# An attention and gated-recurrence kernel on eight cores: filler products left out of two of its pipeline's steps

## The diff under test

The bound from which on each `A(i)` and `scores_of(i)` is preceded by a filler product is raised from step 4 to step 6. Steps 4 and 5 thus lose 13 products each, of 384 columns; step 6 and the last step keep theirs. Nothing else is changed, and no result depends on these products.

```diff
                 def A(i):
-                    if s >= 4:
+                    if s >= 6:
                         keep_clock_late(384)
                     if has(s + 2):
                         if s < 0:
...
                 def scores_of(i):
-                    if s >= 4:
+                    if s >= 6:
                         keep_clock_late(384)
                     if has(s):
                         scores(s, i)
```

## The program it belongs to

```python
h = _layernorm(x) * (1 + ca) + sa
# attention: causal, 16 heads of 8, keys and values from c_kv = h @ W_dkv.T
attn = einsum('bhql,bkl->bhqk', q_lat, c_kv) / sqrt(hs)
attn = softmax(where(causal, attn, -inf))
y = einsum('bhql,hld->bqhd', einsum('bhqk,bkl->bhql', attn, c_kv), v_eff)
x = x + ga * y
h = _layernorm(x) * (1 + cb) + sb
# over the leading axis (8 steps), x being h here:
def step(c, xt):
    ft = sigmoid(xt @ wf.T + c @ uf.T + bf)
    it = sigmoid(xt @ wi.T + c @ ui.T + bi)
    gt = tanh(xt @ wc.T + c @ uc.T + bc)
    return ft * c + it * gt
x = x + gb * tanh(h @ wo.T + c_final @ uo.T + bo)
```

## The kernel as it stood

| | before |
|---|---|
| median of 3 runs, us | 142.1 (141.94 to 142.37) |
| the profiled execution's own time, us | 142.78 |
| its span on the slowest core, us | 140.9 |
| spans of the eight cores, us | 137.4 to 140.9 |
| mean granted TensorE clock of the cores | 0.906 to 0.959 |
| TensorE matmul busy | 119.8 us (85%) |
| TensorE weight load busy | 93.6 us (66%) |
| VectorE busy | 84.4 us (60%) |
| ScalarE busy | 60.8 us (43%) |
| GpSimd busy | 50.0 us (35%) |
| share of the chain that ended last | TensorE 63%, VectorE 21%, DMA 5% |

### Profiler output for the unedited kernel

How to read it: one execution, slowest core, us unless ns; L and a number is a source line. 1 busy time by engine, 2 the same in 40 slices (tenths; PEclk the granted TensorE clock), 3 DMA queues, 4 the chain that set the end, 5 groups by cost and what they waited for, 6 DMA issues and landing times.

```text
span 140.9 us, 3274 instructions; the slowest of 8 cores (137.4 to 140.9 us)
## 1 busy us (share of the span) xinstructions
PE 119.8 (85%) x1212; PEld 93.6 (66%) x1212; DVE 84.4 (60%) x337; ACT 60.8 (43%) x132; POOL 50.0 (35%) x47
## 2 busy tenths in 40 slices
PE   7569886899687998998996799999899979897880
PEld 2147463777455685796795499688687869785640
DVE  6638459229797878946948653959836260637023
ACT  2101344143237487568465374543455554520121
POOL 8491553945828383943850600500100010001000
PEclk9999999869999999996899599999999999999855
DMA  4994049838785662846342703450000000000002
GB/s 99 192 320 154 2 155 205 277 125 208 231 214 203 166 182 103 184 155 137 88 147 65 167 27 128 122 111 0 1 6 0 12 0 0 5 0 0 5 0 77
DMA packets 8145, 15.04 MB, mean 107 GB/s; under 512 B 896, under 2 KB 1600, under 8 KB 8128
## 3 DMA queue, kind: packets, MB, share of 16 engines
q1 hardware_dynamic: 7552, 13.27, 34.2%
q10 hardware_dynamic: 576, 1.55, 4.2%
HBM read 10.30 MB, written 4.46 MB: 105 GB/s over the span
## 4 chain that ended last, share of the span: by engine, by line
PE 63%; DVE 21%; DMA 5%; issue 4%; ACT 4%; POOL 0%; SPq 0%; DVEq 0%
PE psM L750 20%; PE psB L750 14%; PE psA L750 10%; PE psY L750 8%; DMA W<-w 5%; DVE psA L548 4%; PE psG L897 3%; PE psG L750 3%; PE psM L760 3%; DVE Qn L537 2%; ACT Qn L373 2%; DVE gsign L635 1%; ACT hT L351 1%; DVE uu L609 1%; DVE stat L520 1%
## 5 line engine op out<-in xcount | busy, mean ns | idle before, releaser
L548 DVE CUSTOM_DVE_ANT_0 psA<-psA,causal_a 128x256 f32<-128x256 f32 x64 | 35.6, 566 | 15.8 <-PE psA L750 15.4
L391 ACT ACTIVATE P<-psB 128x512 f32<-128x512 f32 x40 | 23.8, 597 | 20.6 <-PE psB L750 20.6
L750 PE MATMUL psA<-Kst,Qst 96*128 96x256 f32 x64 | 26.7, 446 | 5.7 <-DVE bm L548 5.7
L750 PE MATMUL psB<-Qst,Kst 98*128 98x256 f32 (+3 forms) x128 | 25.3, 311 | 0.0
L750 PEld LDWEIGHTS psB<-Qst,Kst 98*128 98x128 f32 x128 | 19.3, 197 | 3.1 <-issue 2.5
L294 POOL TENSOR_TENSOR Qst<-Qn,W 96x1024 fp32r<-96x1024 f32 x8 | 15.1, 1890 | 11.0 <-PE psB L750 9.1
L750 PEld LDWEIGHTS psA<-Kst,Qst 96*128 96x128 f32 x64 | 12.7, 204 | 8.8 <-DVE bm L548 8.0
L302 POOL TENSOR_TENSOR rstd<-varp,expo 128x1 f32<-128x1 f32 (+1 forms) x5 | 2.8, 567 | 42.0 <-DVE varp L594 42.0
L272 POOL TENSOR_TENSOR rstd<-varp,expo 128x4 f32<-128x4 f32 x8 | 8.1, 1012 | 19.2 <-DVE varp L527 19.1
L750 PE MATMUL psM<-share 128*128 128x384 bf16 (+2 forms) x46 | 13.9, 330 | 0.0
L750 PE MATMUL psY<-share 128*128 128x256 bf16 (+1 forms) x38 | 11.5, 378 | 1.0 <-POOL share L267 1.0
(11 more groups left out here) (132 smaller groups left out, 195.0 us busy)
## 6 DMA issues: line engine op xcount, KB each, us to landing
Kst<-scratch SPq DMA_DIRECT2D x24, 256.0 KB, 4.5
scratch<-Kn SPq DMA_DIRECT2D x8, 512.0 KB, 3.6
X<-xk SPq DMA_DIRECT2D x8, 256.0 KB, 5.0
W<-w ACTq DMA_DIRECT2D x1, 768.0 KB, 10.6
W<-w ACTq DMA_DIRECT2D x1, 384.0 KB, 6.3
XO<-xo SPq DMA_DIRECT2D x1, 256.0 KB, 5.5
out<-XO SPq DMA_DIRECT2D x2, 128.0 KB, 1.8
W<-w ACTq DMA_DIRECT2D x1, 199.0 KB, 4.4
```

Of the source, the lines that this page charges most:

```text
L391: act.activation(P[b % 2][:, i], psB[:, (B_ITEMS * b + i) % 2], ACT.Exp, scale=SCALE)\
L548: dve.tensor_tensor_reduce(o, o, causal_a[:, 512 - n:512], 1.0, LOWEST, ALU.add, ALU.max, bm[:, b % 2, i:i + 1]).then_inc(S["a_reduced"], 1)
L750: return pe.matmul(o, l, r, start=start, stop=stop)
```

## Measured

The kernel now needs 1.2% more time.

The changed kernel took 143.95 us (median of 6 runs, 143.55 to 144.29), the kernel before beside it 142.22 us. The ratio is 1.0119, with a 95% interval of 1.0068 to 1.0169: 1.7 us slower. Run again later, beside the last of the experiments, it had a ratio of 1.0110 (1.0032 to 1.0188). Some executions of a kernel on all eight cores run in a slower state, and the ratios and intervals leave those out.

The account below looks back on a forecast made before the run. The prediction took TensorE to set the pace where the change acts. From 142.1 us, 2.1 us of queue time saved and 1.2 us of clock loss added gave about 141.2 us, range 139.4 to 143.5.

Parts of the forecast that it names:

- Sixteen of the 26 stand in the chain, 0.16 us each, and about 2.1 us comes off the path: Steps 4 and 5: six and ten fillers in the chain of waits, 16 x 0.165 = 2.6 us, less 0.5 us.
- The 0.5 us set aside for new waits: Steps 4 and 5: an estimated 0.5 us off the saving, for places where VectorE's reductions become the last to arrive.
- The ten others fill a gap that exists anyway: Around 90 us and from 96.7 to 99.6 us: VectorE holds TensorE up, so fillers there fill an existing gap.
- 0.7 of a fall, 1.2 us, from TensorE's mean share of about 80%: Steps 4 and 5 without fillers: TensorE near 80% busy; a clock fall costs up to 1.7 us, 0.7 counted, 1.2 us.
- The strongest way to the other side: one fall in each step, 143.4 us: Steps 4 and 5, core ending last: one clock fall each, 3.4 us against 2.1 us saved; slower given 0.35.
- The rest moves forward with TensorE's queue: Step 6 and the last step with its serial tail start from TensorE's queue and move forward, about -2.1 us.

Follow-up runs that it names:

- the last of the experiments: Three fillers of 512 columns added in the last step's late idle spot of the kernel before, all its fillers kept; 143.02 us against 142.68 us, ratio 0.9996.

## Afterwards

### Why the prediction was wrong

The prediction said 141.2 us with 0.53 for faster; the kernel took 143.95 us, 1.2% above before and outside the range of 139.4 to 143.5 us.

**The main cause.** The filler products kept TensorE's clock up. Without them its queue has thin spots in which it waits for VectorE, and after them the granted clock often falls to 1.2 GHz, for 3.4 us at a time and on some cores for nearly 7 us. The slowest cores of the changed kernel had three such falls: two in steps 4 and 5, near 91 and 101 us, and one in the last step near 125 us. In steps 4 and 5 two falls stand against the saving: cores of the changed kernel with no fall there took 26.86 us from step 3's products of probabilities and values to step 6's, cores with both 29.77 us, the kernel before 28.54 us. So the removal saves 1.68 us, the two falls cost 2.91 us (1.46 each), and 1.24 us is lost. The third added 0.5 us to the slowest core's end (16.86 against 16.36 us). Together this is 1.74 us. The medians differ by 1.7 us, the spans of the two profiled executions only by 1.0 us, as the changed kernel's slowest core was 0.74 us earlier ahead of the change; so the match is partly luck. In a second profile of the changed kernel the slowest core lost 1.23 us in steps 4 and 5 and 0.31 us at the end.

Two further kernels part the queue from the clock. Sixteen of the 26 fillers stood in the chain of waits: with these alone left out the kernel was 1.0% faster (ratio 0.9904), with no fall in steps 4 and 5 on any core. The other ten stood where TensorE waits for VectorE: with these alone left out it was 1.85% slower (1.0185), the queue saved nothing, and its slowest core had both falls in steps 4 and 5 and none near 125 us. That settles the cause in steps 4 and 5: it is the clock after the thin spots, not the queue. What brings the third fall stays open.

**Sixteen of the 26 stand in the chain, 0.16 us each, and about 2.1 us comes off the path.** The mechanism was right, the size a little off. With these sixteen out and the clock at full level, the stages shrank from 8.34 to 7.75 us and from 9.27 to 8.29 us, and with all 26 out the whole saving is 1.68 us. The 0.5 us set aside for new waits should have been 0.9 (2.6 less 1.68): VectorE's reductions, and ScalarE's second-norm output, which now holds up the gates' input product.

**The ten others fill a gap that exists anyway.** Right as to the queue: without them, a core that kept its clock took 8.34 and 9.27 us, to the hundredth as before. But the prediction dropped them from the account there, and gave them no part in what keeps the clock; its count of falls, next, suffers from that. A filler in a gap costs nothing and is the very one that keeps the clock; leaving them out alone cost 1.85%, about 2.6 us (ratio 1.0185).

**0.7 of a fall, 1.2 us, from TensorE's mean share of about 80%.** This is the step that failed. The price of a fall of 3.4 us was nearly right (up to 1.7 us said, 1.46 and 1.57 us measured); the count was not: the slowest cores had two in steps 4 and 5 and a third in the last step. Nor did every fall last 3.4 us. On two cores of the changed kernel one fall of 6.8 or 6.9 us made steps 4 and 5 take 29.6 and 29.7 us. With only the four fillers at the start of step 4 put back, one such fall cost cores of that kernel some 2.6 us, more than the 1.68 us saved, and it was 0.6% slower than before (1.0064).

The mean share was no guide to the count, and it was also mis-sized: on a core of the changed kernel without a fall TensorE was busy 14.73 of 16.51 us in steps 4 and 5, 89%. Thin spots come nearer. In the two stretches before the falls TensorE was busy 3.30 of 4 us (3.83 before) and 3.09 of 4 us (3.58 before). But the busy share of a stretch doesn't settle it either: two cores in the second profile of the changed kernel were busy 3.00 of 4 us at the turn to step 5 and kept their clock. Leaving out all of step 5's 13 fillers, with step 4's in place, gave no fall in steps 4 and 5 on any core, and a kernel 1.0% faster (0.9897), while with all of step 4's 13 left out and step 5's in place five of eight cores had the fall near 91 us and the two executions that can be compared took 143.07 and 144.67 us, against 142.95 us before. So the same number of fillers gives a gain or, as far as two executions show, a loss, by place.

And the metric is the slowest of eight cores. In the second profile of the changed kernel the fastest core had no fall in steps 4 and 5 and ended at 134.7 us, the slowest had three falls and ended at 142.2 us. Of these 7.5 us the falls in steps 4 and 5 make 2.9 and the end 1.5; the other 3.1 us lie ahead of the change. An expected number of falls per core is the wrong measure for a maximum over eight.

**The strongest way to the other side: one fall in each step, 143.4 us.** This is what came on the slowest cores, with one more in the last step, and the time passed the 143.4 us. The Trainium skill's page "TensorE: Matmul & The Clock Gate", in "HAM oscillation — how this bites in real kernels", tells of matmuls that start at the lower clock after each wait, there a wait of about 3 to 5 us for a DMA. The trace agrees that products slow down after waits (64 products took 2.25 us in place of 1.25 us), but here it happened with waits for VectorE of 0.8 us at the longest, and not after each.

**The rest moves forward with TensorE's queue.** From step 6 on it did, and the next 14.30 us were the same to the hundredth. The end was not: 16.86 us with the fall near 125 us, 16.36 us before, where the clock of the slowest core fell near 133 us, and 15.1 to 15.3 us on the six cores of these two profiles that were quickest there. So a fall near 125 us costs some 1.6 us by itself, but only 0.5 us against the slowest core of before. Three fillers in the idle 0.8 us ahead of it, on top of the change, took the late fall off all cores and brought the time to 0.9952 of before; the same three in the kernel before did nothing (0.9996). So with the late fall taken away the change isn't slower at all, and the late fall is part of the loss. In the two profiles of the changed kernel it came on the seven cores that had both earlier falls, and on no other. But it neither needs them nor follows from them: with the ten fillers ahead of the waits left out alone, three cores had both earlier falls and not the late one, and two had the late one alone. TensorE's wait ahead of it is 0.8 us in both kernels, with 3.20 and 3.18 of 4 us busy. What decides where it comes was not found. Nor is it shown why the kernel with the late fillers had fewer falls in steps 4 and 5 (one core of eight with both) than the changed kernel's first profile (five of eight), since its code is the same up to there; the changed kernel's second profile had two of eight, so the number differs from one execution to the next.

### What to carry to other kernels

A filler in TensorE's queue has two prices: its queue time, which counts only where TensorE sets the pace, and the clock that it keeps, which counts where TensorE waits. Take out those between busy neighbours and keep those in front of a wait; the chain of waits shows which are which (fillers in the chain, fillers absent from it). Judge such a change by its thin spots and by the slowest core, not by the mean load: a saving of 1.68 us was lost to falls of 1.5 us each on the cores that had two or three, and to a single fall of nearly 7 us on others. A thin spot is where a fall can come, and not on every core; the busy share alone didn't tell which.

### What the runs showed of the hardware

The granted clock can fall in one execution and not in another at the same place of the same code: in the second profile of the changed kernel six cores had falls in steps 4 and 5 and two had none, on the same code. It can also stay down for different times at the same place: 3.4 us on six cores, 6.8 and 6.9 us on two, between 96 and 108 us of the changed kernel's first profile. The Trainium skill's page "TensorE: Matmul & The Clock Gate", in "A second HAM failure mode: psum-queue depth-cycling", says that short idle times between groups of matmuls that go round PSUM banks can make the clock go back and forth. The trace agrees: the row scores use two banks of `psA` in turn, TensorE's waits for them came to 1.4 us in three pieces on the slowest core, the longest 0.8 us, and one or two falls came in steps 4 and 5 on 14 of the 16 cores of two profiles. Little idle time goes ahead of a fall here, and much hangs on a few short products: four at the start of step 4 kept the clock there on all eight cores, and with nine more in step 4 all eight kept it at the turn to step 5.
